# Cross-attention: queries and keys as two float32r parts in 48 rows on alternating array halves, one value round per quad

## What was changed

Queries and keys are split into two float32r parts (a first part from ScalarE, the rest from VectorE) instead of three bfloat16 parts; the six stacked products of 16 rows become three (first-first, first-second, second-first), 48 rows. Two heads lie in one stack, at partitions 0 and 64, so that score tiles use 64-row halves of TensorE by turns. The bytes of a stack stay 48 x 4 = 96 x 2 for each column. The maximum's three rows are still bfloat16 values, now held as float32r, and come in two transfers. The value products of a quad go in one round of four with 512 columns, in the first half of the next quad, instead of two rounds with 256.

```diff
-ROWS = 6 * HD
+ROWS = 3 * HD
+SIDE = 64
-QPARTS = ((0, 0, 3), (3, 1, 2), (5, 2, 1))
+QPARTS = ((0, 0, 2), (2, 1, 1))
+KPARTS = ((0, 2), (2, 1))
...
-        parts = sb("parts", [P, 4, 3, S], BF16)
-        rest = sb("rest", [P, 2, S])
+        parts = sb("parts", [P, 4, 2, S], F32R)
...
-        qs = sb("qs", [P, UNITS, G, S], BF16)
-        ks = sb("ks", [P, UNITS, G, S], BF16)
+        qs = sb("qs", [P, UNITS, PAIRS, S], F32R)
+        ks = sb("ks", [P, UNITS, PAIRS, S], F32R)
...
                 for rows, dst in ((q_rows, qs), (k_rows, ks)):
-                    src = rows[b, g // 2, :, :, bass.ts(g % 2, G)].rearrange("c d h t -> (c d) h t")
-                    sp.dma_start(dst[0:ROWS, g], src).then_inc(s_load[g], DMA)
+                    own = rows[b, g // 2].rearrange("r d (u c i) t -> r d u c i t", u=2, i=2)
+                    for i in range(2):
+                        src = own[:, :, g % 2, :, i].rearrange("r d c t -> (r d) c t")
+                        sp.dma_start(dst[SIDE * i:SIDE * i + ROWS, g].bitcast(F32), src).then_inc(s_load[g], DMA)
...
-            def third_parts(b, own):
-                for k in own:
-                    pool.wait_ge(s_p2, 4 * b + k + 1)
-                    nc.gpsimd.tensor_tensor(parts[:, k, 2, :], rest[:, k % 2, :], parts[:, k, 1, :],
-                                            ALU.subtract).then_inc(s_p3, 1)
...
-            def second_parts(b, own):
-                for k in own:
-                    act.wait_ge(s_rest, 4 * b + k + 1)
-                    nc.scalar.activation(parts[:, k, 1, :], rest[:, k % 2, :], ACT.Identity).then_inc(s_p2, 1)
...
-                dve.wait_ge(s_p3, 4 * b + k - 1 if k > 1 else 4 * b)
-                nc.vector.tensor_tensor(rest[:, k % 2, :], prj[k], parts[:, k, 0, :], ALU.subtract)\
+                nc.vector.tensor_tensor(parts[:, k, 1, :], prj[k], parts[:, k, 0, :].bitcast(F32), ALU.subtract)\
                   .then_inc(s_rest, 1)
...
-                r = nc.tensor.matmul(bank[:, j % 2, :], qs[0:ROWS, g, j, bass.ts(t, P)], ks[0:ROWS, g, j, :],
+                i = 1 - j % 2
+                own = slice(SIDE * i, SIDE * i + ROWS)
+                r = nc.tensor.matmul(bank[:, i, :], qs[own, g, j // 2, bass.ts(t, P)], ks[own, g, j // 2, :],
                                      start=True, stop=True)
...
-                nc.tensor.matmul(bank, ks[0:ROWS + MROWS, g, j, bass.ts(t, P)], qs[0:ROWS + MROWS, g, j, :],
+                i = j % 2
+                own = slice(SIDE * i, SIDE * i + ROWS + MROWS)
+                nc.tensor.matmul(bank, ks[own, g, j // 2, bass.ts(t, P)], qs[own, g, j // 2, :],
                                  start=True, stop=True).then_inc(s_st, 1)
...
-                    last = nc.tensor.matmul(pv_ps[32 * j:32 * j + 32, own], v_st[:, g, t, j, :],
-                                            probs[:, q % 4, j, own], start=(t == 0 and half == 0),
-                                            stop=(t == T - 1 and half == 1), skip_group_check=True)
+                    last = nc.tensor.matmul(pv_ps[32 * j:32 * j + 32, :], v_st[:, g, t, j, :], probs[:, q % 4, j, :],
+                                            start=(t == 0), stop=(t == T - 1), skip_group_check=True)
...
-                    if q:
-                        values_product(b, q - 1, half)
-                    elif not first:
-                        values_product(b - 1, QUADS - 1, half)
+                    if half == 0 and q:
+                        values_product(b, q - 1)
+                    elif half == 0 and not first:
+                        values_product(b - 1, QUADS - 1)
```

More of the change, by code:

```diff
@@ L21 @@
 BF16 = mybir.dt.bfloat16
+F32R = mybir.dt.float32r
 ALU = mybir.AluOpType
@@ L32 @@
 FT = DM // P
-ROWS = 6 * HD
+ROWS = 3 * HD
+SIDE = 64
+PAIRS = G // 2
 MROWS = 3
@@ L54, in sem @@
             return stack.enter_context(nc.semaphore(name))
-        q_rows = nc.dram_tensor("q_rows", (B, 2, 6, HD, HEADS // 2, S), BF16, kind="Internal").ap()
-        k_rows = nc.dram_tensor("k_rows", (B, 2, 6, HD, HEADS // 2, S), BF16, kind="Internal").ap()
+        q_rows = nc.dram_tensor("q_rows", (B, 2, 3, HD, HEADS // 2, S), F32, kind="Internal").ap()
+        k_rows = nc.dram_tensor("k_rows", (B, 2, 3, HD, HEADS // 2, S), F32, kind="Internal").ap()
         unit_out = nc.dram_tensor("unit_out", (B, UNITS, G, 32, S), F32, kind="Internal").ap()
@@ L80, in build @@
         lnT = sb("lnT", [P, 3, FT, S])
-        parts = sb("parts", [P, 4, 3, S], BF16)
-        rest = sb("rest", [P, 2, S])
+        parts = sb("parts", [P, 4, 2, S], F32R)
         v_all = sb("v_all", [P, B * T, DM])
-        qs = sb("qs", [P, UNITS, G, S], BF16)
-        ks = sb("ks", [P, UNITS, G, S], BF16)
[L87 to L90, removed]
+        qs = sb("qs", [P, UNITS, PAIRS, S], F32R)
+        ks = sb("ks", [P, UNITS, PAIRS, S], F32R)
+        neg_max = sb("neg_max", [P, 4, 2, PAIRS, T])
+        m_rest = sb("m_rest", [P, 2, PAIRS * T])
+        m_parts = sb("m_parts", [P, 2, 2, MROWS, PAIRS * T], BF16)
+        m_rows = sb("m_rows", [MROWS * G * T, 2, P], F32R)
         v_st = sb("v_st", [P, UNITS, T, G, 32])
@@ L119, in build @@
         s_tr, s_tev, s_prj, s_vprj, s_vev = sem("s_tr"), sem("s_tev"), sem("s_prj"), sem("s_vprj"), sem("s_vev")
-        s_p1, s_rest, s_p2, s_p3, s_xr = sem("s_p1"), sem("s_rest"), sem("s_p2"), sem("s_p3"), sem("s_xr")
+        s_p1, s_rest, s_xr = sem("s_p1"), sem("s_rest"), sem("s_xr")
         s_pw = [sem(f"s_pw{k}") for k in range(4)]
@@ L165, in write_parts @@
                 for k in own:
-                    wait_alone(sp, "sp", s_p3, 4 * b + k + 1)
+                    wait_alone(sp, "sp", s_rest, 4 * b + k + 1)
                     if k < 2:
@@ L169, in write_parts @@
                             dst = q_rows[b, k % 2, row:row + n].rearrange("c d h t -> (d h) c t")
-                            src = parts[:, k, part, :].unsqueeze(1).to_broadcast([P, n, S])
+                            src = parts[:, k, part, :].bitcast(F32).unsqueeze(1).to_broadcast([P, n, S])
                             sp.dma_start(dst, src).then_inc(s_pw[k], DMA)
                     else:
-                        for row, n in ((0, 3), (3, 2), (5, 1)):
+                        for row, n in KPARTS:
                             dst = k_rows[b, k % 2, row:row + n].rearrange("c d h t -> (d h) c t")
-                            sp.dma_start(dst, parts[:, k, 0:n, :]).then_inc(s_pw[k], DMA)
+                            sp.dma_start(dst, parts[:, k, 0:n, :].bitcast(F32)).then_inc(s_pw[k], DMA)
             def load_stacks(b, g):
-                wait_alone(sp, "sp", s_pw[g // 2], 3 * DMA * (b + 1))
-                wait_alone(sp, "sp", s_pw[2 + g // 2], 3 * DMA * (b + 1))
+                wait_alone(sp, "sp", s_pw[g // 2], 2 * DMA * (b + 1))
+                wait_alone(sp, "sp", s_pw[2 + g // 2], 2 * DMA * (b + 1))
                 for rows, dst in ((q_rows, qs), (k_rows, ks)):
-                    src = rows[b, g // 2, :, :, bass.ts(g % 2, G)].rearrange("c d h t -> (c d) h t")
-                    sp.dma_start(dst[0:ROWS, g], src).then_inc(s_load[g], DMA)
+                    own = rows[b, g // 2].rearrange("r d (u c i) t -> r d u c i t", u=2, i=2)
+                    for i in range(2):
+                        src = own[:, :, g % 2, :, i].rearrange("r d c t -> (r d) c t")
+                        sp.dma_start(dst[SIDE * i:SIDE * i + ROWS, g].bitcast(F32), src).then_inc(s_load[g], DMA)
             def write_max_rows(w, slot, par):
                 wait_alone(sp, "sp", s_mtev, w + 1)
-                sp.dma_start(qs[ROWS:ROWS + MROWS, slot], m_rows[:, par, :]).then_inc(s_mrow[slot], DMA)
+                for i in range(2):
+                    first = SIDE * i + ROWS
+                    sp.dma_start(qs[first:first + MROWS, slot].bitcast(F32),
+                                 m_rows[bass.ts(i, MROWS * PAIRS * T), par, :].bitcast(F32))\
+                      .then_inc(s_mrow[slot], DMA)
             def store_unit(b, g):
@@ L264, in _ @@
             write_parts(0)
+            wait_alone(sp, "sp", s_ones, 2)
             load_stacks(0, 0)
@@ L293, in _ @@
         def _(pool):
-            nc.gpsimd.memset(ks[ROWS:P, :, :, :], 1.0).then_inc(s_ones, 1)
-            pool.wait_ge(s_ones, 1)
+            for i in range(2):
+                nc.gpsimd.memset(ks[SIDE * i + 32:SIDE * i + 64, :, :, :].bitcast(F32), 1.0).then_inc(s_ones, 1)
+            pool.wait_ge(s_ones, 2)
             nc.gpsimd.memset(v_st[:, :, :, :, HD:32], 1.0).then_inc(s_vones, 1)
@@ L319, in minus_max_parts @@
                     pool.wait_ge(s_mt, w - 1)
-                src = neg_max[:, g, :, :].rearrange("p j t -> p (j t)")
+                src = neg_max[:, g].rearrange("p i c t -> p i (c t)")
                 mp, mr = m_parts[:, g % 2], m_rest[:, :, :]
-                nc.gpsimd.tensor_tensor(mp[:, 0, :], src, zeros[:, 0:G * T], ALU.add).then_inc(s_mstep, 1)
```

(58 more changed lines are left out.)

## What the kernel has to compute

```python
# q = x, k = v = ctx_1024: (4, 512, 256)
qh = split_heads(layer_norm(q, ln_q_g, ln_q_b) @ w_q.T)     # (4, 16, 512, 16)
kh = split_heads(layer_norm(k, ln_k_g, ln_k_b) @ w_k.T)
vh = split_heads(layer_norm(v, ln_v_g, ln_v_b) @ w_v.T)
scores = einsum('bhqp,bhkp->bhqk', qh, kh) / sqrt(16)
ctx = einsum('bhqk,bhkp->bhqp', softmax(scores, -1), vh)
return q + (merge_heads(ctx) @ w_fc.T + b_fc)
```

## Where the time went without the edit

| | |
|---|---|
| time, median of 3 (lowest to highest) | 289.34 us (288.68 to 289.8) |
| span of the profiled execution, its own time | 287.6 us, first to last instruction |
| granted TensorE clock, mean | 0.994 |
| PE busy | 275.5 us (96%) |
| VectorE (DVE) busy | 212.8 us (74%) |
| ScalarE (ACT) busy | 194.5 us (68%) |
| GpSimd (POOL) busy | 73.5 us (26%) |
| share of PE in the chain that ended last | 76% |

### One profiled run, no edit

How to read it: one execution, slowest core, us unless ns; L and a number is a source line. 1 busy time by engine, 2 the same in 40 slices (tenths; PEclk the granted TensorE clock), 3 DMA queues, 4 the chain that set the end, 5 groups by cost and what they waited for, 6 DMA issues and landing times.

```text
span 287.6 us, 6153 instructions
## 1 busy us (share of the span) xinstructions
PE 275.5 (96%) x1828; PEld 107.8 (37%) x1828; DVE 212.8 (74%) x292; ACT 194.5 (68%) x364; POOL 73.5 (26%) x127
## 2 busy tenths in 40 slices
PE   8698997899899999999999999999999999999995
PEld 3355563734333233332333333233332333323384
DVE  4889794769978777787877878787787878735056
ACT  2286784682677777777777777777877777697700
POOL 9223654361721020202102020210206062020052
PEclk9999999799999999999999999999999999999999
DMA  7767998696645134140514415342341531112346
GB/s 217 249 232 280 289 314 302 203 309 228 220 114 148 67 103 121 52 140 32 160 42 126 132 41 153 93 159 55 112 125 48 145 115 39 38 39 80 113 149 215
DMA packets 31153, 41.71 MB, mean 145 GB/s; under 512 B 4256, under 2 KB 23968, under 8 KB 31136
## 3 DMA queue, kind: packets, MB, share of 16 engines
q1 hardware_dynamic: 31136, 41.50, 45.9%
HBM read 22.32 MB, written 18.97 MB: 144 GB/s over the span
## 4 chain that ended last, share of the span: by engine, by line
PE 76%; issue 7%; DVE 5%; DMA 4%; SPq 4%; POOL 1%; ACT 1%; POOLq 0%; ACTq 0%; DVEq 0%
PE ps L720 25%; PE ps L705 23%; PE ps L681 18%; PE ps L735 4%; DMA q_rows<-parts 3%; DVE neg_max L546 2%; PE ps L637 2%; DMA bias<-b_fc 2%; SPq L175 1%; PE ps L657 1%; SPq L171 1%; POOL parts L305 1%; PE ps L630 1%; DVE rest L538 1%; PE ps L690 1%
## 5 line engine op out<-in xcount | busy, mean ns | idle before, releaser
L546 DVE TENSOR_REDUCE neg_max<-ps 128x2 f32<-128x1024 f32 x128 | 155.8, 1224 | 41.0 <-PE ps L681 40.9
L468 ACT ACTIVATE probs<-ps 128x512 f32<-128x512 f32 x256 | 139.1, 595 | 40.3 <-PE ps L705 39.4
L681 PE MATMUL ps<-ks,qs 96*128 96x512 bf16 x256 | 95.4, 381 | 1.4 <-DVE neg_max L546 1.1
L705 PE MATMUL ps<-qs,ks 99*128 99x512 bf16 x256 | 96.4, 384 | 0.1
L720 PE MATMUL ps<-probs,v_st 128*32 128x256 f32 x1024 | 81.6, 391 | 0.0
L705 PEld LDWEIGHTS ps<-qs,ks 99*128 99x128 bf16 x256 | 23.9, 97 | 61.1 <-ACT probs L468 45.9
L322 POOL TENSOR_TENSOR m_parts<-neg_max,zeros 128x16 bf16<-128x16 f32 x16 | 3.6, 222 | 147.3 <-DVE neg_max L546 147.3
L720 PEld LDWEIGHTS ps<-probs,v_st 128*32 128x32 f32 x1024 | 20.2, 108 | 53.7 <-issue 52.3
L681 PEld LDWEIGHTS ps<-ks,qs 96*128 96x128 bf16 x256 | 24.7, 98 | 21.4 <-DVE neg_max L546 4.8
L305 POOL TENSOR_TENSOR parts<-rest,parts 128x512 bf16<-128x512 f32 x16 | 18.2, 1156 | 34.1 <-ACT parts L413 34.1
L400 ACT ACTIVATE lnT<-ps,lnc 128x512 f32<-128x512 f32 x24 | 16.9, 780 | 10.0 <-PE ps L630 10.0
(11 more groups left out here) (46 smaller groups left out, 151.3 us busy)
## 6 DMA issues: line engine op xcount, KB each, us to landing
qs<-q_rows SPq DMA_DIRECT2D x16, 384.0 KB, 4.1
ks<-k_rows SPq DMA_DIRECT2D x16, 384.0 KB, 4.7
unit_out<-o_sb SPq DMA_DIRECT2D x16, 256.0 KB, 2.0
q_rows<-parts SPq DMA_DIRECT2D x8, 384.0 KB, 3.6
k_rows<-parts SPq DMA_DIRECT2D x8, 384.0 KB, 3.1
cin<-context SPq DMA_DIRECT2D x4, 512.0 KB, 4.4
q_rows<-parts SPq DMA_DIRECT2D x8, 256.0 KB, 3.5
k_rows<-parts SPq DMA_DIRECT2D x8, 256.0 KB, 3.4
```

The lines of the kernel that those rows point to most:

```text
L468: nc.scalar.activation(probs[:, q % 4, s % G, :], score_bank(m, last)[0], ACT.Exp, scale=SCALE)\
L546: nc.vector.tensor_reduce(neg_max[:, g, 2 * h:2 * h + 2, t], scores, AX.X, ALU.max, negate=True).then_inc(s_red, 1)
L681: r = nc.tensor.matmul(bank[:, j % 2, :], qs[0:ROWS, g, j, bass.ts(t, P)], ks[0:ROWS, g, j, :], start=True, stop=True)
L705: nc.tensor.matmul(bank, ks[0:ROWS + MROWS, g, j, bass.ts(t, P)], qs[0:ROWS + MROWS, g, j, :], start=True, stop=True).then_inc(s_st, 1)
```

## Forecast, written ahead of the run

TensorE was taken as the bound from 72 to about 260 us, until VectorE limits; 28 us from shorter quads plus 4 us before 72 us gave 289.3 - 32 = 257 us, range 246 to 275.

## Measured

The edit cost 2.3% of the run time.

The kernel became slower: 297.04 us median (293.58 to 304.17), against 289.34 before; the ratio is 1.0232, with a 95% interval of 1.0179 to 1.0285. So it is slower beyond the noise; whether by more than 2 per cent is not settled. The profiled execution is the fastest of the new kernel's runs (293.58 us, span 291.8, mean granted clock 0.982); two others at clock 0.965 and 0.971 had spans of 295.2 and 294.5 us. Before, the span was 287.6 us at 0.994.

The account below looks back on a forecast made before the run.

Parts of the forecast that it names:

- quads of 2.65 us instead of 3.10: Middle stretch: a quad expected at 2.65 us, saving 0.45 us over some 62 quads, 28 us.
- Whatever the change takes from TensorE there comes off the end, until VectorE becomes the limit: From 72 to about 260 us: TensorE, busy 50.00 of 50 us, sets the time; VectorE, at 79 per cent, is next.
- The sum over engines: Per quad: TensorE 2.85 us without overlap of array halves, about 2.6 with it; VectorE's two reductions set a floor near 2.5.
- The value round's size: One round of 512 columns replaces two of 256: 1.05 us with its gap instead of 1.32.
- The 0.27 us less per quad: Saving per quad claimed from merging the two value rounds into one.
- The score products: Float32r score products: one pass, 0.22 us each as bfloat16; overlap of opposite halves frees up to 0.9 us more per quad.
- The end: Last quads, VectorE idle and ScalarE busy 18.51 of 22 us: less is won than in the middle; no size given.
- Before 72 us: Ahead of the quads: GpSimd's third parts (1.16 us each) and ScalarE's second parts leave the chain, 4 us gained.
- The way to a slower kernel that was named: Score products: float32r in two passes, 0.46 us each, unoverlapped; quad 4.7 us, time about 390 us; chance of slower 0.15.

## Review

### Why the prediction was wrong

The forecast was 257 us, faster by 32; the kernel took 297.04 instead of 289.34. Of the 32 us, 28 were to come from quads of 2.65 us instead of 3.10, and 4 from the time ahead of them.

**The main cause.** The value products of a quad were put into one unbroken round of 1.0 us in TensorE's order, and the score tiles behind it feed ScalarE through only two PSUM banks. Those two banks hold 1.1 us of exponentials; the round, the products before it and the score product after it keep TensorE away for longer: 1.95 us pass from the issue of the last score product ahead of the round (134.22 us) to the first exponential behind it (136.17 us). So ScalarE runs dry for 0.83 us in a quad and TensorE then waits 0.45 us for banks. The loop is: round 0.99, score product to exponential 0.53, two exponentials 1.08, hand-over 0.06, score and max product before the next round 0.43 us; 3.09 us, just the 3.10 us that a TensorE without a visible pause needed before. In the mean over the middle, at full clock, a quad took 3.20 us against 3.13 before. What TensorE was spared became waiting. This is shown by undoing the round alone: with two rounds of 256 columns again, and everything else as changed, the kernel took 274.23 us (ratio to the original 0.951) and a quad 2.69 us, 2.78 in the mean, although TensorE had more to do. With the round alone on the original bfloat16 products it took 292.69 us (ratio 1.0145) and a quad 3.10 us. The float32r part alone gains 4.9 per cent with two rounds; behind the long round it gains nothing.

**"Whatever the change takes from TensorE there comes off the end, until VectorE becomes the limit."** This step failed. It was read from TensorE being busy for 50.00 of 50 us, and it is true of an engine that is 100 per cent busy only for as long as no loop through another engine is nearly as long. ScalarE's 37.64 of 50 us looked like 25 per cent of slack; but the slack lay in the gaps between TensorE's bursts, and a longer burst makes a longer gap. The sum over engines (TensorE 2.65 us, VectorE 2.5) has no term for the hand-over between them. Halving the width of the exponentials, with the long round and TensorE's work unchanged, brought a quad to 2.69 us where the clock was full (2.76 in the mean from 224 to 249 us), which shows that the loop does go through ScalarE.

**The value round's size** was right: 1.05 us was forecast with the gap of 0.09 us before it, and 0.99 us from its start to the next product was measured, 1.08 with that gap. The 0.27 us less per quad did not arrive, for the reason above.

**The score products** were forecast at one pass of 0.22 us each, with some overlap of the two array halves. That was about right in sum, wrong in its parts. Two products in opposite halves start together; the next pair follows 0.34 us later when nothing else is waited for. So two cost 0.34 us instead of 2 x 0.22 = 0.44, and the four of a half, with the gap before the round, 0.77 us instead of 0.98. One float32r product is not worth 0.22 us but 0.34 within its half (two in the same half start that far apart), and the overlap pays for that. From these pieces TensorE's own work for a quad with the long round is, by my estimate, 0.99 + 0.77 + 0.68 = about 2.4 us, so the 2.65 us forecast was not too low for TensorE alone. That two rounds gave 2.69 us is chance: it is another kernel.

Weight loads went from 97 to 187 ns. The Trainium skill says of this, in "TensorE: Matmul & The Clock Gate" under "The mechanism", that weight loads overlap with running matmuls only when the row groups differ. The records here differ from that: in the changed kernel the weight load of a score product (132.65 us) starts 0.11 us after a max product in the same half (132.54), well before that score product itself (132.88).

```profile
132.54 0.50 PE L675 MATMUL ps<-ks,qs 48*128 48x512 f32 x1
132.65 0.19 PEld L701 LDWEIGHTS ps<-qs,ks 51*128 51x128 f32 x1
132.88 0.40 PE L701 MATMUL ps<-qs,ks 51*128 51x512 f32 x1
```

In the kernel before, a load of 0.10 us at 153.95 us starts 0.01 us after a product on the same rows (153.94).

The same page, under "Weight-path perf modes", lists a fast weight load for 128 columns of weights that are not FP32; the trace has 97 ns for bfloat16 and 187 ns for float32r, which the recorder shows as f32, and no run here tells whether that mode is the cause.

**The end**, where VectorE is idle, was forecast with "less is won". That was too kind: the last quads of the changed kernel took 2.66 us instead of 2.22, since the round sits right behind the exponentials it needs and in front of the next two score tiles. Put behind the second half's tiles, it left them at 2.14 us, the middle at 3.10, and the time at 291.55 us (ratio 1.0073).

**Before 72 us** 4 us were forecast, since GpSimd's third parts and ScalarE's second parts leave the chain, and the first round came 3.5 us earlier (74.61 us instead of 78.14). The size was right. With the long round alone, on the old bfloat16 parts, the first round came at 76.87 us; with the new parts and two rounds, at 74.43 us. So the larger part of the gain goes with the new parts; which of the two named steps gave it was not tested.

**The clock** was not in the forecast. In the profiled execution it was granted at half, 1.2 GHz, for most of 75 to 82 us, and two quads took 4.25 and 4.50 us instead of 3.10 and 3.27: 2.4 us. Other runs of the same kernel had a lower mean clock (0.965) and were 3.4 us longer. So of the 7.7 us by which the median got longer, my estimate is that 2.4 + 3.4 = 5.8 go with the clock, if the 3.4 us of those other runs are the clock's too, which no profile shows; the rest is what the middle and the end cost beyond the 3.5 us gained ahead. But the clock is not why the 28 us did not come: the quads at full clock are no shorter than before, and at a mean clock of 0.968, lower than here, the kernel with two rounds was 5 per cent faster than the original.

**The way to a slower kernel that was named**, float32r in two passes of 0.46 us each and a time of 390 us, is not what happened: each float32r product left one record, and pairs of them followed 0.34 us apart, less than two of bfloat16.

### What to carry to other kernels

When an engine at 100 per cent is relieved, look for the longest loop of hand-overs through it before counting the gain. With two buffers between a producer and a consumer, add up what the consumer takes to empty them, the hand-overs on either side, and the unbroken piece of other work in the producer's order, and compare the sum with the producer's own work. Here that is 1.08 + 0.53 + 0.06 + 0.43 + 0.99 = 3.09 us against about 2.4; with two rounds of 0.57 us the sum is 2.67, level with TensorE's own 2 x (0.57 + 0.77) = 2.68 us, and 2.69 was measured. Merging two rounds into a longer one saves the producer time and takes the consumer's supply away. More buffers would be another way out; no run tried a third score bank in the middle. A combined change is worth splitting, since one part of this one, the float32r products, was 5 per cent faster by itself.

### What the runs showed of the hardware that was not expected

Float32r products in 64-row halves, at a granted clock of 1.00: two products in opposite halves start within 0.1 us of each other and the pair repeats every 0.34 us (135.64 and 135.98 us in the changed kernel); two in one half also start 0.34 us apart (153.92 and 154.26 us with both products of a pair in one half).

The granted clock fell to 1.2 GHz at the start of the second phase, between 72 and 84 us, in the profile of every kernel with float32r products, and in neither bfloat16 kernel there (1.00 from 72 to 100 us in the original and in the one with the long round alone). The mean from 72 to 100 us was 0.88 in the changed kernel, 0.94 with the round moved, 0.70 with two rounds, 0.65 with shorter exponentials and 0.51 with both products of a pair in one half. Ahead of it TensorE had been busy for 3.55 and 3.14 us in two stretches of 4 us (64 to 72 us) of the changed kernel; in the original, 3.54 and 3.33 of 4 us (68 to 76 us) were followed by no fall. The pauses ahead of the fall were a little longer, and the products that followed were others; which of the two decides, if either does, stays open.
